# One maximum over two score banks, and one bank for all products of a slot

## What was changed

The A tiles get two pairs of banks in place of three single banks. The two products of a pair write the two banks of it, and one reduce of VectorE reads both and writes two maxima; it waits for both products, and TensorE waits for a pair once, before its first product. The planned products now all go to one bank (`USES` gives side 0 to each) with one pair of semaphores.

```diff
-A_RING, B_RING = 3, 2
+A_RING, B_RING = 2, 2
...
-        banks = [ctx.enter_context(nc.psum_tensor(f"bank{i}", [P, 512], F32)) for i in range(8)]
+        pairs = [ctx.enter_context(nc.psum_tensor(f"pair{i}", [P, 2, 512], F32)) for i in range(A_RING)]
+        banks = [pair[:, n, :] for pair in pairs for n in range(2)]
+        banks += [ctx.enter_context(nc.psum_tensor(f"bank{i}", [P, 512], F32)) for i in range(2 * A_RING, 8)]
...
-    return {t: (n % 2, n // 2) for n, t in enumerate(order)}
+    return {t: (0, n) for n, t in enumerate(order)}
...
-        misc_ready, misc_read = [sem("ready0"), sem("ready1")], [sem("read0"), sem("read1")]
+        misc_ready, misc_read = [sem("ready")], [sem("read")]
...
-        a_bank, b_bank, pv_bank, misc = banks[0:3], banks[3:5], banks[5], banks[6:8]
+        b_bank, pv_bank, misc = banks[4:6], banks[6], banks[7:8]
...
-                if no >= A_RING:
-                    pe.wait_ge(a_read, no - A_RING + 1)
+                if n % 2 == 0 and no // 2 >= A_RING:
+                    pe.wait_ge(a_read, no // 2 - A_RING + 1)
...
-                nc.tensor.matmul(a_bank[no % A_RING][:, :], q[r, par, h // 2, at * P:(at + 1) * P], k[r, par, h // 2, :],
+                nc.tensor.matmul(pairs[no // 2 % A_RING][:, 1 - n % 2, :], q[r, par, h // 2, at * P:(at + 1) * P], k[r, par, h // 2, :],
...
-            def reduce_head(s, n):
-                no, g = s * G + n, s // TT
-                dve.wait_ge(a_ready, no + 1)
-                c = column(head_of(n, True))
-                V.tensor_reduce(mx[:, g % 2, s % TT, c:c + 1], a_bank[no % A_RING][:, :], X, ALU.max).then_inc(a_read, 1)
+            def reduce_pair(s, n):
+                no, g = s * G // 2 + n, s // TT
+                dve.wait_ge(a_ready, 2 * no + 2)
+                V.tensor_reduce(mx[:, g % 2, s % TT, n:G:2], pairs[no % A_RING][:, :, :], X, ALU.max).then_inc(a_read, 1)
...
-                dve.wait_ge(a_read, (g + 1) * TT * G)
+                dve.wait_ge(a_read, (g + 1) * TT * G // 2)
...
-                    reduce_head(s + LEAD, 0)
-                    reduce_head(s + LEAD, 1)
+                    reduce_pair(s + LEAD, 0)
...
-                    reduce_head(s + LEAD, 2)
-                    reduce_head(s + LEAD, 3)
+                    reduce_pair(s + LEAD, 1)
```

More of the change, by code:

```diff
@@ L90, in program @@
         parts_dram = nc.dram_tensor("parts_dram", [2, 2 * E, S], F16).ap()
-        attention(nc, dram, banks, w, start, region, expert, first_row, raw, raw_in, xs, parts_dram, out)
+        attention(nc, dram, pairs, banks, w, start, region, expert, first_row, raw, raw_in, xs, parts_dram, out)
         with ExitStack() as own:
@@ L176, in column, with attention @@
     return h % 2 * 2 + h // 2
-def attention(nc, dram, banks, w, start, region, expert, first_row, raw, raw_in, xs, parts_dram, out):
+def attention(nc, dram, pairs, banks, w, start, region, expert, first_row, raw, raw_in, xs, parts_dram, out):
     with ExitStack() as own:
```

## The computation

```python
q, k, v = (qkv[0], qkv[1], qkv[2])
attn = softmax(einsum('bhid,bhjd->bhij', q, k) / sqrt(HD), axis=-1)
coh = sigmoid(tanh(comb @ Wc1.T + bc1) @ Wc2.T + bc2).transpose(0, 2, 1)
mod = attn * coh[..., None]
mod = mod / (mod.sum(-1, keepdims=True) + 1e-08)
mod = (1.0 - fi) * mod + fi * fa[:, None, :, None]
out = einsum('bhij,bhjd->bhid', mod, v)
x = x + out @ Wout.T + bout
...
x = x + _L1_cond_ref(x, ...)
```

## The kernel as it stood

| | |
|---|---|
| median of three runs | 1082.77 us (1082.11 to 1083.04) |
| the profiled execution | 1084.24 us, span 1082.4 us |
| stage of the heads | about 60 to 540 us of the span |
| experts | about 560 us to the end |

### Profiler output for the unedited kernel

How to read it: one execution, slowest core, us unless ns; L and a number is a source line. 1 busy time by engine, 2 the same in 40 slices (tenths; PEclk the granted TensorE clock), 3 DMA queues, 4 the chain that set the end, 5 groups by cost and what they waited for, 6 DMA issues and landing times. The chain is left out here.

```text
span 1082.4 us, 24543 instructions
## 1 busy us (share of the span) xinstructions
PE 938.8 (87%) x7142; PEld 575.2 (53%) x7143; DVE 745.3 (69%) x1514; ACT 548.0 (51%) x1129; POOL 606.1 (56%) x740
## 2 busy tenths in 40 slices
PE   2789999999989899999950388899999999999993
PEld 1322342333333242423220277798999898989892
DVE  6477888898888988898813468865555555656562
ACT  2227876767767676776830355533333333333330
POOL 3323434555464554634343137777777878787874
PEclk9689999999999999999975589999999999999997
DMA  4716151633627071551171547532333323232322
GB/s 150 117 50 98 40 69 50 125 74 93 106 76 123 16 126 40 112 146 42 40 308 52 207 156 196 147 58 45 52 48 47 53 43 57 42 58 41 59 41 29
DMA packets 77409, 92.89 MB, mean 86 GB/s; under 512 B 18824, under 2 KB 69024, under 8 KB 75168
## 3 DMA queue, kind: packets, MB, share of 16 engines
q1 hardware_dynamic: 59216, 59.52, 24.5%
q0 software_dynamic: 14304, 19.15, 10.6%
q10 hardware_dynamic: 3824, 13.40, 3.6%
HBM read 53.22 MB, written 38.68 MB: 85 GB/s over the span
## 5 line engine op out<-in xcount | busy, mean ns | idle before, releaser
L817 DVE TENSOR_REDUCE mx<-bank 128x1 f32<-128x512 f32 x512 | 327.0, 683 | 57.5 <-PE bank L524 54.0
L769 ACT ACTIVATE pr<-bank 128x512 f32<-128x512 f32 x512 | 277.6, 596 | 69.3 <-PE bank L535 68.2
L1293 POOL TENSOR_TENSOR hl<-hf,hh 128x256 f16<-128x256 f32 x316 | 238.9, 1176 | 127.2 <-DVE y_dest L1256 77.5
L1189 ACT ACTIVATE hf<-bank,w_b 128x256 f32<-128x256 f32 x316 | 132.7, 471 | 274.2 <-PE bank L1136 274.2
L1239 DVE CAST hh<-hf 128x256 f16<-128x256 f32 x316 | 165.1, 536 | 129.9 <-ACT hf L1189 121.7
L524 PE MATMUL bank<-k,q 48*128 48x512 f16 x512 | 167.3, 393 | 17.1 <-DVE mx L817 17.0
L535 PE MATMUL bank<-q,k 49*128 49x512 f16 x512 | 167.2, 393 | 12.4 <-ACT pr L769 8.6
L1136 PE MATMUL bank<-hh,w_hi 128*128 128x256 f16 x624 | 170.1, 273 | 0.0
L1136 PE MATMUL bank<-hh,w_lo 128*128 128x256 f16 x624 | 170.1, 273 | 0.0
L1136 PE MATMUL bank<-hl,w_hi 128*128 128x256 f16 x624 | 170.1, 273 | 0.0
L548 PE MATMUL bank<-pr,v 128*17 128x512 f32 x1024 | 138.5, 613 | 1.1 <-ACT pr L769 1.1
(11 more groups left out here) (224 smaller groups left out, 1436.4 us busy)
## 6 DMA issues: line engine op xcount, KB each, us to landing
raw<-in_we ACTq DMA_DIRECT2D x12, 1024.0 KB, 4.8
x_tile<-xs SPq DMA_DIRECT2D x41, 256.0 KB, 3.4
parts_dram<-parts SPq DMA_DIRECT2D x16, 512.0 KB
xs<-pads SPq DMA_DIRECT2D x8, 816.0 KB, 6.6
q<-parts_dram SPq DMA_DIRECT2D x48, 128.0 KB, 6.5
k<-parts_dram SPq DMA_DIRECT2D x48, 128.0 KB, 7.3
xT<-in_xT SPq DMA_DIRECT2D x8, 512.0 KB, 4.6
xr<-in_x SPq DMA_DIRECT2D x8, 512.0 KB, 5.7
```

Of the source, the lines that this page charges most:

```text
L769: nc.scalar.activation(pr[:, s % TT, n, :], b_bank[no % B_RING][:, :], ACT.Exp, scale=SCALE).then_inc(b_read, 1)
L817: V.tensor_reduce(mx[:, g % 2, s % TT, c:c + 1], a_bank[no % A_RING][:, :], X, ALU.max).then_inc(a_read, 1)
L1189: nc.scalar.activation(hf[which][:, par, m, :], layer[which][m // 2][:, m % 2 * TS:(m % 2 + 1) * TS], ACT.Relu, bias=bias[which][:, bass.d ...
L1293: nc.gpsimd.tensor_tensor(hl[which][:, par, m, :], hf[which][:, par, m, :], hh[which][:, par, m, :], ALU.subtract).then_inc(lo[which], 1)
```

## Measured

The kernel now needs 9.5% more time.

The changed kernel takes 1186.09 us (median of nine runs, 1180.8 to 1189.52), the kernel before 1082.45 us beside it: a ratio of 1.0953, 95% interval 1.0928 to 1.0977. It is 103.6 us slower, outside the forecast range (1108 to 1160 us) and about twice the loss of 54 us that was forecast.

What follows compares the result with a forecast made beforehand. TensorE was taken to bound the heads' stage (busy 150.3 of 160 us). Waits of 9.7 us a batch, less 2 and 1, gave 6.7, or 54 over 8 batches: 1136 us, 8 times in 10 between 1108 and 1160.

Steps and rivals of the forecast that it cites:

- The waits at the one bank: Second planned product of a slot waits until the first is evicted from the shared bank: 9.7 us a batch slower.
- The 2 us a batch that TensorE was to get back: Deducted from the waits for idle time TensorE already has and VectorE's lag that the stalls let it catch up.
- The 1 us a batch credited to the merging: VectorE's maxima: merging saves one start-up, 0.05 to 0.1 us a pair; mostly hidden by waits, so 1 us a batch gained.
- The products ahead of the first batch: Products standing one behind another before the first batch: cost a few us more or hide under the loads.
- the 3 us given back: Taken off the 9.7 us of waits a batch: 2 for idle time and VectorE's catching up, 1 for the merged maxima.
- The way to the other side: VectorE's lag sets the slots; half of 26 us saved on VectorE shows, ending near 1070 us; chance of faster 0.05.

## Looking back

### Why the prediction was wrong

**The main cause of the measured outcome.** With two banks for the planned products, TensorE went on with the second product of a slot while the first was being evicted. With one it stands still until that eviction is done. Two thirds of this waiting (41.5 of 62.3 us in seven batches of the changed kernel) is for the eviction of the transposes ot, three VectorE instructions queued behind the reduce of the score tiles. Giving the products one bank and changing nothing else took 1176.8 us, 91 of the 104 us that the change costs (ratio 1.0837 against 1.0953). In seven batches TensorE's idle time rose by 56.7 us there, and the waits for the evictions sum to 56.0.

**The waits at the one bank: right in their places and number, and near in size.** The prediction put 1.5 us on each of four products behind ot, 1.3 on c1 behind vs, 1.0 on v behind the transposes of att and 0.7 each on two more, 9.7 us a batch. The trace of the changed kernel has 62.3 us of such waits in seven batches, 8.9 a batch: 1.66 us a wait behind ot, 1.14, 0.83, and 0.58 and 0.86 for the last two. These are idle times alone. The 1.5 us was meant as the delay of the next product's start, and that was 1.85 us in the slot looked at (2.34 us after the transposes began, where it had been 0.49). Turning the order of the two products in the four slots with ot, in the changed kernel, took back 34 us (1151.9 us): in seven batches 19.5 us of idle and 11.8 us of busy time.

**The 2 us a batch that TensorE was to get back: wrong.** The prediction took these off because TensorE already had idle time and because VectorE would catch up during the stalls. They did not come. Idle time rose by 60.5 us in seven batches, nearly the full 62.3 of the waits. The idle time of before was in other places: its wait of the scores for the maxima, 13.3 us, only fell to 9.2. In these slots TensorE had run back to back, and the stalls were added nearly whole. This deduction is the first step that failed.

**The 1 us a batch credited to the merging: wrong in sign.** The prediction itself had seen that the merged reduce must wait for its second product, and that VectorE waits for TensorE ahead of most reduces, and still booked a gain. One start saved is worth 0.07 us a pair, within the 0.05 to 0.1 that it had estimated. The later start costs more, because these reduces stand ahead of the eviction that TensorE waits for, and because the second score product can itself be late: 0.48 us behind the first, where the prediction had about 0.2, in a slot where the B tile between them waits for ScalarE. Four single banks with one bank for the products took 1162.6 us; the changed kernel, which merges the reduces over the same banks, takes 1186.1. With four single banks and two reduces, but the first of them held until both products were there, it was 1187.3 us, and with only the release of the banks made coarser 1164.1. So the later start alone gives what the merging costs (24.7 us against 23.5, within the intervals). Less than half of it is waiting: in seven batches the merging adds 9.3 us of idle and 10.5 us of busy time. The fourth bank that the pairs bring worked the other way: with one bank for the products, four single banks for the scores took 14.2 us less than three, most of it ahead of the first batch.

**Left out: TensorE's busy time.** The prediction put it at nothing. For the same 2712 matmuls of seven batches it rose from 397.7 to 419.75 us. The granted clock fell from 0.97 to 0.94 in the mean. Taken as time at half speed, that is 0.06 of 420.4 us before and 0.12 of 502.9 after, 25 and 60 us, of which half is lost: 13 and 30, so about 17 of the 22 us. The rest is time that had been covered. In the slot looked at the transposes take 0.66 us, and before the change the next product started 0.49 us after them, so the last 0.17 us ran under it; behind a stall nothing runs under them. By an estimate from this one slot, 49 such stalls make 8 us. The two terms give 25 for the 22 measured, as close as a clock of two digits lets one say. With one bank alone, where the clock did not move and the stalls are 49 too, busy time rose by 10.5 us, of which the same estimate gives 8; the rest stays open.

**What lowered the clock: not isolated.** The one bank alone left it at 0.97, and filling the idle time there with matmuls changed nothing (488.1 against 487.6 us). The late start on four single banks had 0.94, like the changed kernel. But the late start alone does not do it either: with the order of the two products turned, the changed kernel keeps its merged reduce and has 0.97. What the two kernels at 0.94 share is the late start with the transposes ot ahead of the other product, and so waits of 1.7 us behind them, where one bank alone has at most 1.5. In the trace of the changed kernel 13 stretches at the lower level begin in the seven batches, and 12 of them begin within 1.7 us of the end of a wait of 1.68 to 1.84 us. In the kernel before seven begin, five of them behind its waits of 2.6 us. That is one trace of each kernel. The clock of the whole span, taken over all executions, points the same way: 0.92 in the mean for the two kernels, 0.93 to 0.94 for all the others. It ties the lower clock to the long waits, but no run changed the length of the waits alone.

**The products ahead of the first batch: too small.** The prediction gave "a few us more" or nothing. The two traces show 11.8 us to the first ez (85.0 and 96.8). There each product waits for the eviction of the one ahead of it, 0.87 us behind every pj, and the step of the matmuls stays at 0.43 us where it had come down to 0.22. The six other kernels with one bank for the products reached this point at 92.5 to 101.9 us, so its size varies by some us from run to run or kernel to kernel.

**The sum.** A batch was forecast at 6.7 us more, 9.7 of waits less 3 given back, and measured at 11.8: 8.6 of idle time and 3.1 of busy time. So the steps that failed are the 3 us given back, which did not come, and the busy time, which was in no term; the time ahead of the first batch adds to them. The waits themselves, the main cause, were sized near: 9.7 us a batch against 8.9.

**The way to the other side.** The prediction's rival had VectorE's lag set the slots, so that the merging would end near 1070 us. VectorE had 12 us less to do in seven batches (359.8 to 347.8) and waited 120.0 us for the scores ahead of its reduces where it had waited 40.4; it did not set the slots. What held TensorE was the place of one eviction in VectorE's queue and not the sum of VectorE's work.

### What to carry to other kernels

Ahead of giving up a second buffer, list the places where its two users stand one behind the other on the engine that fills it, and read the end of the first eviction and the start of the second user off the timeline. On an engine that runs back to back there, the difference was added nearly whole here; don't discount it for idle time that stands elsewhere. Add the end of the first product, which the next one had covered (0.17 us here), and leave room for the clock (some 17 of the 82.5 us that seven batches lost here). Where two users must share a buffer, put the one with the quick eviction first. A merged instruction starts with its last input: where its engine is already waiting for inputs, merging saves one start (0.07 us here) and gives the wait for the other input to everything queued behind it. In the slot looked at, the reduces started 0.45 us behind the start of the second score product, where with single banks and no such wait they had started beside it.

### What was not expected of the hardware

The lower clock lasts longer than the idle time ahead of it. In the changed kernel TensorE sat idle for 1.84 us behind a 2.29 us instruction of VectorE and its queue, ran on at the upper level for 1.4 us, and then its clock fell to half: the window 209.40 to 216.00 has a granted clock of 0.50, and the product with v takes 1.91 us in it where it takes 1.05 elsewhere.

```profile
207.98 0.39 PE L526 MATMUL pair<-k,q 48*128 48x512 f16 x2 [1.84 <-DVE mx L818]
...
209.17 0.41 PE L604 MATMUL bank<-x_high,wk_hi 128*128 128x512 f16 x1
209.39 0.62 PE L604 MATMUL bank<-x_high,wk_lo 128*128 128x512 f16 x1
...
212.48 1.91 PE L550 MATMUL bank<-pr,v 128*17 128x512 f32 x8
```

Ahead of the first batch the clock that the window view gives and the matmuls disagree. From 26.7 to 33.0 us of the changed kernel the window says 1.00, yet matmuls of 512 columns stand 0.43 us apart, between waits of 0.87 us for an eviction:

```profile
26.70:33.00 6.30, 5.42 (x12) 1.44 (x12) 0.00 (x0) 0.69 (x1) 3.46 (x4) 1.00 0.00 0
```

```profile
26.72 0.58 PE L604 MATMUL bank<-x_high,wk_hi 128*128 128x512 f16 x1 [0.87 <-ACT full L728]
27.09 0.63 PE L604 MATMUL bank<-x_high,wk_lo 128*128 128x512 f16 x1
```

The kernel before ran the same products at 0.22 us apart from 24 us on. 512 columns in 0.43 us is 1.2 GHz and in 0.22 us 2.4 GHz, and the trace's own first record of the clock explains the 1.00: it lies at 72.9 us in the changed kernel (at 23.9 in the kernel before, just where its step goes from 0.43 to 0.22), and ahead of it the view has nothing to read. So the start of the page's clock row is to be read with the spacing of the matmuls beside it. The Trainium skill, "TensorE: Matmul & The Clock Gate", section "Seeing it yourself", warns that the records of the clock's changes have been seen to be unreliable; what misleads here is a stretch without a record, and the first record of the kernel before agrees with its matmuls.
